# Transformer layer with a mixture of experts: expert counting inside the shared expert's loop, chunked store, early slot loads, more maxima before the first scores

## The edit

Four things. In shared, the matmuls that count the experts' tokens are issued at the loop's steps 10, 11 and 12 and not behind the loop; VectorE adds the results of two chunks of tokens, then makes the slots, then adds those of the other two, and each chunk's result is stored once it is there. In shared, too, the first three groups of slots for the routed stage are loaded, for all sequences but the last (whose slots are filled later), and counted on semaphores that outlive the stage. In attend eight more maxima are formed and reduced behind the first chunk's row and ahead of the first scores. In route the bias of the output projection is added by two matmuls of one row (a high and a low float16 half) into the projection's sum; GpSimd's sum is gone, and VectorE adds the input itself.

```diff
+NXG = 3
+
+FIRST, FILL, LIMIT, RATE, CARRY, SPREAD = 8, 8, 96, 1.35, 800, 1.4
...
     plan = []
     first = done[0] + FIRST
+
+    fill = range(first, first + FILL)
     over = 0.0
-    n = first
+    n = first + FILL
     for k, (c, j) in enumerate(steps):
 
         left = sum(map(reduce_time, range(n, len(units)))) / sum(map(step_time, range(k, len(steps))))
         plan.append((list(range(a, n)), [x for x in range(len(done)) if a < done[x] <= n]))
     assert n == len(units)
     first_rows = [c for c in range(len(done)) if done[c] <= first]
+    fill_rows = [c for c in range(len(done)) if first < done[c] <= first + FILL]
...
                 nc.gpsimd.memset(eps[:, :], EPS).then_inc(s_eps, 1)
-                for s in range(NT + 7):
-                    if s < NT:
-                        i = s
-                        if i % TPC == 0:
-                            pool.wait_ge(s_x[i // TPC], 16)
-                        nc.gpsimd.tensor_tensor(x1v[:, i, :], xin[:, i, :], b_o[:, :], ALU.add).then_inc(s_xb, 1)
-                    if s >= 7:
-                        i = s - 7
-                        pool.wait_ge(s_xh, i + 1)
-                        nc.gpsimd.tensor_tensor(x_hl[:, i, D:2 * D], x1v[:, i, :], x_hl[:, i, 0:D], ALU.subtract).then_inc(s_xl, 1)
+                for i in range(NT):
+                    pool.wait_ge(s_xh, i + 1)
+                    nc.gpsimd.tensor_tensor(x_hl[:, i, D:2 * D], x1v[:, i, :], x_hl[:, i, 0:D], ALU.subtract).then_inc(s_xl, 1)
...
+                for n in fill:
+                    maximum(n)
+                rows = fill_rows
                 for k, (c, j) in enumerate(steps):
...
+                for n in fill:
+                    reduce(n)
+                for c in fill_rows:
+                    rows(c)
                 for k, (c, j) in enumerate(steps):
...
+                        for half in range(2):
+                            nc.tensor.matmul(wp_[i % 2][:, 0:D], ones[0:1, :], b_hl[0:1, half, QKV:QKV + D], start=(half == 0), stop=False)
                         n = 0
                         for c in range(C):
                             for part, wh in ((ah, 0), (ah, 1), (al, 0)):
                                 mm = nc.tensor.matmul(wp_[i % 2][:, 0:D], part[i % 3][:, c * P:(c + 1) * P], wo_w[:, c, wh * D:(wh + 1) * D],
-                                                      start=(n == 0), stop=(n == 3 * C - 1))
+                                                      start=False, stop=(n == 3 * C - 1))
...
+                        if i % TPC == 0:
+                            dve.wait_ge(s_x[i // TPC], 16)
                         dve.wait_ge(s_w, i + 1)
-                        dve.wait_ge(s_xb, i + 1)
-                        nc.vector.tensor_tensor(x1v[:, i, :], wp_[i % 2][:, 0:D], x1v[:, i, :], ALU.add).then_inc(s_y1, 1)
+                        nc.vector.tensor_tensor(x1v[:, i, :], wp_[i % 2][:, 0:D], xin[:, i, :], ALU.add).then_inc(s_y1, 1)
...
+    COUNT = 2 * NS + SKEW
...
+                def counted():
+                    pe.wait_ge(s_chosen, 1)
+                    for i in range(NT):
+                        mm = nc.tensor.matmul(few[0:NE, 0:1], chosen[:, i * NE:(i + 1) * NE], ones[:, 0:1], start=(i == 0), stop=(i == NT - 1))
+                    mm.then_inc(s_count, 1)
+                    nc.tensor.matmul(pos[:, :], earlier[:, :], chosen[:, :], start=True, stop=False)
+                    for i in range(1, NT):
+                        nc.tensor.matmul(pos[:, i * NE:], ones[:, :], chosen[:, 0:(NT - i) * NE], start=False, stop=False)
+
+                def placed():
+                    pe.wait_ge(s_tiles, 1)
+                    nc.tensor.matmul(pos[:, :], tiles_b[:, :], below[:, :], start=False, stop=True).then_inc(s_pos, 1)
+                    nc.tensor.matmul(few[0:NE, 0:1], upto[:, :], tiles_b[:, 0:1], start=True, stop=True).then_inc(s_end, 1)
+
+                def numbered():
+                    pe.wait_ge(s_passed, 1)
+                    nc.tensor.matmul(few[0:NE, 0:TILES], ones[0:NE, 0:NE], passed[:, :], start=True, stop=True).then_inc(s_tile, 1)
+
                 for s in range(STEPS + SKEW):
+                    for at, part in ((COUNT, counted), (COUNT + 1, placed), (COUNT + 2, numbered)):
+                        if s == at:
+                            part()
...
-                for n in range(NC):
+                for n in range(2):
                     outputs(n)
...
+                for n in range(2, NC):
+                    outputs(n)
             @block.sync
             def _(sp):
-                sp.wait_ge(s_t2, 2 * NC)
-                sp.dma_start(acc_dram, x1[:, :]).then_inc(s_acc, 16)
-                sp.wait_ge(s_acc, 16)
+                if b:
+                    for g in range(NXG):
+                        sp.dma_start(groups(attn)[:, g, :, :], x_slots[g * CH:(g + 1) * CH, :].rearrange("(t p) c -> p t c", p=P)).then_inc(s_xr[g], 16)
+                for n in range(NC):
+                    sp.wait_ge(s_t2, 2 * (n + 1))
+                    sp.dma_start(acc_dram[:, n * TPC * D:(n + 1) * TPC * D], x1[:, n * TPC * D:(n + 1) * TPC * D]).then_inc(s_acc, 16)
+                sp.wait_ge(s_acc, 16 * NC)
         retire(S)
 
 
-def routed(nc, sb, pb, sems, retire, b, w_all, attn, x_row, slot, tile_e, x_slots, y_slots, acc, acc_dram, id16, out, s_sent, s_added):
+def groups(attn):
+    return attn[:, 0:NXG * TPC * XROW].rearrange("p (n t c) -> p n t c", n=NXG, t=TPC)
...
-                    if g < GROUPS:
+                    if g < GROUPS and (g >= NXG or b == B - 1):
                         if g >= NXG:
                             sp.wait_ge(s_tr, g - NXG + 1)
                             sp.wait_ge(s_wc, TPC * (g - NXG + 1))
-                        sp.dma_start(xg[:, g % NXG, :, :], x_slots[b % 2][g * CH:(g + 1) * CH, :].rearrange("(t p) c -> p t c", p=P)).then_inc(s_x[g % NXG], 16)
+                        sp.dma_start(xg[:, g % NXG, :, :], x_slots[b % 2][g * CH:(g + 1) * CH, :].rearrange("(t p) c -> p t c", p=P)).then_inc(s_xr[g % NXG], 16)
...
-                    pe.wait_ge(s_x[g % NXG], 16 * (g // NXG + 1))
+                    pe.wait_ge(s_xr[g % NXG], 16 * (counted[g % NXG] + g // NXG + 1))
...
```

More of the change, by code:

```diff
@@ L49 @@
 NYG = 12
-FIRST, LIMIT, RATE, CARRY, SPREAD = 8, 96, 1.35, 800, 1.4
+NXG = 3
+FIRST, FILL, LIMIT, RATE, CARRY, SPREAD = 8, 8, 96, 1.35, 800, 1.4
 VALUES = "values"
@@ L85, in sems @@
             return [named[n] for n in names]
+        s_xr = sems(ctx, *(f"rows{n}" for n in range(NXG)))
         s_sent, *s_added = sems(ctx, "sent", *(f"added{n}" for n in range(NT)))
@@ L94, in layer @@
         gate_w = sb("gate_w", [P, C, 2, NE], f16)
-        b_o = sb("b_o", [P, D], f32)
-        b_hl = sb("b_hl", [P, 2, QKV], f16)
+        b_hl = sb("b_hl", [P, 2, QKV + D], f16)
         b_e = sb("b_e", [P, NE], f32)
@@ L130, in layer @@
             s_stage = sb("s_stage", [P, C * (QKV + D + NE)], f32, st)
-            b_stage = sb("b_stage", [P, QKV], f32, st)
+            b_stage = sb("b_stage", [P, QKV + D], f32, st)
             steps_i = sb("steps_i", [NE, P + NT], i32, st)
@@ L135, in layer @@
                 st, "s_const", "s_small", "s_whi", "s_wlo", "s_one", "s_tri")
-            consts = [(b_o[:, :], bo),
-                      (b_e[:, :], ebias), (id32[:, :], eye32), (id16[:, :], eye16)]
+            consts = [(b_e[:, :], ebias), (id32[:, :], eye32), (id16[:, :], eye16)]
             consts += [(to[at:at + HALF, half, :], of[half * HALF:(half + 1) * HALF, :])
@@ L153, in _ @@
                 sp.dma_start(s_stage[:, go:go + C * NE], gate).then_inc(s_small, 16)
-                sp.dma_start(b_stage[:, :], bqkv).then_inc(s_small, 16)
+                sp.dma_start(b_stage[:, 0:QKV], bqkv).then_inc(s_small, 16)
+                sp.dma_start(b_stage[:, QKV:QKV + D], bo).then_inc(s_small, 16)
                 for dst, src in consts:
@@ L160, in _ @@
             def _(act):
-                act.wait_ge(s_small, 64)
+                act.wait_ge(s_small, 80)
                 for src, scale, hi, _lo in splits:
@@ L209, in layer @@
                     score = sb("score", [P, NT, NE], f32, ffn_ctx)
-                    route(nc, sb, pb, sems, retire, b, x, w_dram, w_all, attn, wo_w, b_o, gate_w, id32, id16, x1, x1t, x_hl, score)
+                    route(nc, sb, pb, sems, retire, b, x, w_dram, w_all, attn, wo_w, b_hl, ones, gate_w, id32, id16, x1, x1t, x_hl, score)
                     shared(nc, sb, pb, sems, retire, b, w_all, b_e, ones, earlier, upto, below, number, full,
-                           x1, x1t, x_row, score, slot[b % 2], tile_e[b % 2], acc_dram[b % 2])
+                           x1, x1t, x_row, score, slot[b % 2], tile_e[b % 2], acc_dram[b % 2], attn, x_slots[(b - 1) % 2], s_xr)
                 if b:
                     routed(nc, sb, pb, sems, retire, b - 1, w_all, attn, x_row, slot, tile_e[(b - 1) % 2], x_slots, y_slots,
-                           acc, acc_dram, id16, out, s_sent, s_added)
```

(41 more changed lines are left out.)

## The computation

```python
# x: (4, 2048, 256); 16 query heads of 16 in 4 groups; 32 experts of 128, 6 chosen per token; shared expert of 512
def attention(x):
    q, k, v = rope(x @ Wq + bq), rope(x @ Wk + bk), x @ Wv + bv     # k and v repeated for the 4 heads of a group
    s = where(causal, q @ k.T / 4, -inf)
    return softmax(s) @ v @ Wo + bo

x = layernorm(x + attention(x))
scores = sigmoid(x @ gate_w.T)
sc = scores + e_bias
# 8 groups of 4 experts: a group's score is the sum of its best 2; the best 4 groups stay
idx = top_k(where(group stays, sc, 0), 6)
w = 2.5 * scores[idx] / (scores[idx].sum() + 1e-20)
moe = sum over the 6 experts e of a token: w_e * (relu(x @ up_e.T) ** 2) @ down_e.T
shared = (relu(x @ shared_up.T) ** 2) @ shared_down.T
out = layernorm(x + moe + shared)
```

## The kernel as it stood

| | before |
|---|---|
| median time (3 runs) | 3296.02 us |
| profiled execution, time and span | 3296.3 us, 3294.2 us |
| TensorE, matmuls | 2608.8 us, 79% of the span |
| VectorE | 2413.4 us, 73% |
| ScalarE | 1893.8 us, 57% |
| GpSimd | 1500.0 us, 46% |
| mean granted clock of TensorE | 0.88 |
| VectorE in route, waiting for GpSimd's sum with the bias | 7.4 us in all |

### One profiled run, no edit

How to read it: one execution, slowest core, us unless ns; L and a number is a source line. 1 busy time by engine, 2 the same in 40 slices (tenths; PEclk the granted TensorE clock), 3 DMA queues, 4 the chain that set the end, 5 groups by cost and what they waited for, 6 DMA issues and landing times. The chain is left out here.

```text
span 3294.2 us, 66251 instructions
## 1 busy us (share of the span) xinstructions
PE 2608.8 (79%) x23180; PEld 1282.0 (39%) x23180; DVE 2413.4 (73%) x5824; ACT 1893.8 (57%) x3062; POOL 1500.0 (46%) x1463
## 2 busy tenths in 40 slices
PE   6899997789999777689999886768999977757700
PEld 3222234432223457542223356633222345646600
DVE  6799976579997547588998466777989764667734
ACT  4467784436777537644778645653677853656700
POOL 1244345312333367202555466511455546718866
PEclk9689998869999889867999898986999989989955
DMA  2323344100110339701222228921223233979953
GB/s 64 129 104 130 126 159 170 55 9 37 43 53 30 149 108 328 228 27 20 40 40 40 43 119 292 304 94 33 33 37 43 34 148 116 322 245 273 285 146 119
DMA packets 241547, 393.02 MB, mean 119 GB/s; under 512 B 20928, under 2 KB 207168, under 8 KB 238144
## 3 DMA queue, kind: packets, MB, share of 16 engines
q1 hardware_dynamic: 173056, 262.91, 23.7%
q0 software_dynamic: 68160, 125.88, 15.3%
HBM read 200.49 MB, written 187.70 MB: 118 GB/s over the span
## 5 line engine op out<-in xcount | busy, mean ns | idle before, releaser
L779 DVE TENSOR_REDUCE mxp<-mx 128x1 f32<-128x512 f32 (+3 forms) x2304 | 1371.7, 654 | 249.5 <-PE mx L582 149.8
L684 ACT ACTIVATE pt<-sc 128x1024 f32<-128x1024 f32 (+3 forms) x1280 | 1095.2, 896 | 534.5 <-PE sc L604 525.2
L578 PE MATMUL mx<-ks,qs 48*128 48x512 f16 (+3 forms) x2560 | 827.7, 383 | 57.3 <-DVE mxp L779 29.0
L604 PE MATMUL sc<-qs,ks 50*128 50x512 f16 (+3 forms) x2560 | 605.5, 364 | 53.5 <-ACT pt L684 36.0
L755 POOL TENSOR_SCALAR_AFFINE_SELECT pt<-pt 128x512 f32<-128x512 f32 x256 | 162.9, 636 | 1060.8 <-ACT pt L684 1060.3
L619 PE MATMUL pv<-pt,vs 128*32 128x512 f32 (+3 forms) x5120 | 639.8, 573 | 4.6 <-POOL pt L755 2.5
L578 PEld LDWEIGHTS mx<-ks,qs 48*128 48x128 f16 x2560 | 212.0, 96 | 701.6 <-DVE mxp L779 632.4
L1313 POOL DMA_INDIRECT x_slots<-x_row,slot x288 | 300.3, 1043 | 119.7 <-issue 108.7
L1343 DVE COPY wt<-w_all 128x1024 f16 x512 | 217.1, 434 | 183.4 <-issue 136.2
L740 POOL DMA_INDIRECT acc<-y_slots,slot x192 | 297.2, 1548 | 54.7 <-issue 51.8
L1245 PE MATMUL px<-id,attn 128*128 128x128 f16 x2048 | 145.1, 227 | 199.9 <-DVE xt L1359 103.4
(11 more groups left out here) (168 smaller groups left out, 3481.5 us busy)
## 6 DMA issues: line engine op xcount, KB each, us to landing
attn<-x_slots SPq DMA_DIRECT2D x128, 576.0 KB, 6.0
y_slots<-ys SPq DMA_DIRECT2D x128, 512.0 KB
x_slots<-empty SPq DMA_DIRECT2D x64, 576.0 KB, 4.9
w_all<-w_dram SPq DMA_DIRECT2D x16, 2304.0 KB, 19.8
w_dram<-w_out POOLq DMA_DIRECT2D x12, 768.0 KB, 3.9
xs<-xt SPq DMA_DIRECT2D x16, 512.0 KB, 4.1
xin<-x SPq DMA_DIRECT2D x16, 512.0 KB, 6.1
acc_dram<-x SPq DMA_DIRECT2D x4, 2048.0 KB, 6.2
```

Of the source, the lines that this page charges most:

```text
L578: mm = nc.tensor.matmul(mx[at % NMX][:, i * w:(i + 1) * w], qs[lo:lo + M_ROW, q0:q0 + P], ks[lo:lo + M_ROW, kcol(c) + c0:kcol(c) + c0 + w] ...
L604: mm = nc.tensor.matmul(sc[at % NSC][:, par, 0:CH - r], ks[lo:lo + M_ROW + 2, kcol(c) + j * P:kcol(c) + (j + 1) * P], qs[lo:lo + M_ROW + 2 ...
L684: nc.scalar.activation(pt[k % NP][:, 2 * pair:2 * pair + 2, r:CH], sc[at % NSC][:, :, 0:CH - r], ACT.Exp, scale=DH ** -0.5).then_inc(s_ex, 1)
L779: nc.vector.reduce_max(mxp[c % 2][:, piece, col:col + 2 * len(heads) - 1:2], mx[at % NMX][:, 0:len(heads) * w].rearrange("p (h w) -> p h w ...
```

## Timing with the edit

Faster: a run takes 1.1% less time than it did.

The changed kernel takes 3256.47 us (median of 6 runs, 3244.63 to 3261.18), the kernel before 3294.62 us (6 runs beside them). The ratio is 0.9892, interval 0.9874 to 0.9911: 36 us faster by the ratio, 1.1% (38 us between the two medians).

The account below looks back on a forecast made before the run. The prediction took TensorE and VectorE as nearly full in attend, VectorE as routed's bound and the store as setting shared's tail. Attend 11 + routed 7 - shared 4 + route 4 = 18 us gained, giving 3278 us, range 3262 to 3295.

Parts of the forecast that it names:

- what the hole is worth: In attend, ahead of the first scores: two thirds of the hole come back, 2.5 to 3 us a sequence, 11 us in all.
- The early load: At the start of routed: the copy of the transposed slots no longer waits 2.42 us, in three of four stages, 7 us.
- The counting in the shared loop: In shared: counting moves from the tail into the loop, lengthening it by 3 us; 1 us slower a sequence, 4 us.
- the tail: End of shared, set by the store: a quarter's store comes back some 2 us sooner, but starts behind a slower loop.
- The bias in route: In route: GpSimd's 0.7 us and VectorE's 7.4 us of waits go, two short matmuls fit TensorE's slack; 4 us gained.
- The strongest way to the other side: In attend: maxima delay first scores by 3 us, removal frees no bound engine, counting costs full time; 3302 us (slower: 0.04).

## Review

### Why the direction was right and the gain was twice the forecast

**The main cause.** Eight more maxima (a maximum is a unit of TensorE's scores and VectorE's reduction of it) now run while the first chunk's row of maxima goes through its DMA, where TensorE had idled 4.3 us and VectorE 6.1 us in each sequence. Without them, all else of the change kept, the kernel took 3289.2 us, ratio 0.9990 to the kernel before, against 0.9892 with them: 32 of the 36 us. In the traces attend, the stage in which they run, is 37.4 us shorter over the four sequences, of which 21.9 us lie in the steps of the first chunk of queries (steps 1 to 4) and 12.5 us in those of the second (steps 5 to 8).

**The step that failed: what the hole is worth.** The forecast took the 4.3 us of hole a sequence and let only two thirds of them come back, 11 us in all, since "the last steps hold no maxima"; the eight maxima brought 32 us, the share of the clock (next paragraph) among them. The right question was which step gets lighter. The plan takes all eight from one step, the fourth, where the maxima still missing for chunk 3's row are formed in one run, 22 units before and 14 after. ScalarE has next to nothing to do beside that run: it idled 7.41 and 5.21 us in it, now 3.33 and 3.96 us. Work taken from it shortens the stretch of steps 1 to 4: that fell from 21.8 to 16.1 us in three sequences and to 17.2 us in one, 0.71 us for each unit moved in the three, 5.5 us a sequence over all. With the eight placed ahead of the row's transposes, so that the hole stayed empty, the run was as short, but the first exponential (ScalarE's first work on scores) came 3.5 us later and the ratio was 0.9936. That is 14 us of the gain lost; its trace has 14.5 us of later starts, and also a clock that came back later in the steps of chunk 2 (9.3 us), against 4.2 us gained in those of chunk 1.

**The step that was missing: the clock.** The forecast counted nothing for the granted clock. The steps of chunk 2 take 13.1 or 11.0 us before and 9.0 us after, with the same 80 matmuls and TensorE nearly full: at a granted clock of 0.50 to 0.63 before (1.2 GHz most of the time), at 0.87 after. In the changed kernel the clock rose to 2.4 GHz 2.2 to 2.4 us after chunk 2's first exponential, in the kernel before 8 to 14 us after it. That is 12.5 us of the traces. The early return was seen only with the eight maxima: of the eight sequences profiled with them in the hole six took 9.0 us, of the 24 of the six kernels without just these eight in the hole none took under 10.8 us. They don't ensure it: the other two of the eight, with the same code of attend and 16.0 and 16.1 us in chunk 1's steps, took 11.5 and 12.9 us. So it isn't shown how many of the 12.5 us other executions of the changed kernel get, and some of them may be luck of this profile. What brings the return about is open. Nine matmuls without use in the hole (TensorE idle 0.29 us there and not 4.3) left the time at 3288.99 us and the stretch at 11.0 to 13.1 us. Four maxima in the hole, which leave a run of 18 units in step 4, had 10.9 to 13.1 us; twelve, with the hole full and a run of 10, had 10.9 to 13.1 us again. "TensorE: Matmul & The Clock Gate" of the Trainium skill, Part 1, says that TensorE is slowed by default and that activity releases it. By that rule the nine matmuls ought to help if anything; the trace with them shows 0.58 and 0.50 in the two stretches of the fourth sequence (0.50 to 0.58 and 0.50 to 0.63 in the kernel before), so here activity of that kind in that place wasn't what was lacking.

**The early load: right for the first copy.** Forecast: the first copy of the transposed slots 2.42 us sooner in three stages, 7 us. It came 1.64, 2.34 and 2.38 us sooner, 6.4 us. With the loads put back the ratio is 0.9911 against 0.9892, 6 us, with intervals that overlap; that the whole program gains these 6 us fits, but isn't shown.

**The counting in the shared loop: wrong sign, small.** Forecast: the loop 3 us longer and the tail 2 us shorter a sequence, 4 us lost in all. The loop's last matmul comes 2.6 to 3.6 us later, 2.8 us in the fourth sequence. The tail there, from the last store's issue to the next stage, fell from 7.1 to 3.5 us: the store of the whole landed 6.2 us after its issue, that of a quarter lands after 2.6 us, and no counting follows. The stages are 2.3 us shorter in all. The term that was mis-sized is the tail.

**The bias in route: wrong sign.** The forecast let the two bias matmuls vanish in TensorE's slack and took 4 us off for GpSimd's sum. The first sum did come 0.5 to 1.1 us sooner in three of the four sequences. But the clock is at 1.2 GHz for the first tiles, where the pair costs 0.60 us a tile, and the transposes behind it come later by that. ScalarE waits for them, then loads its table for the square root (1.28 us), and VectorE stands idle for it: its wait there rose from 0.6 to 5.1 us in all. The 7.4 us of waits for GpSimd that were to go became 8.4 us of waits for TensorE and the input's DMA. By the fourth tile route is 0.9 to 1.6 us behind, and it stays so: 5.1 us lost in all and not 4 won. This miss and that of the shared loop, 9 and 6 us with opposite signs, nearly cancel, which is luck.

**The strongest way to the other side** was that the eight maxima delay the first scores by 3 us. They don't: the first exponential starts at 17.0 us with them and at 17.0 to 17.5 us without. Nor is it so that their removal later frees no engine, as the 5.5 us a sequence in chunk 1's steps show. With twelve maxima in the hole the first exponential does start later, at 19.1 us.

### What to carry to other kernels

Work that is moved into a hole can be worth more or less than the length of the hole; it is worth what the place it leaves was costing: look up which step gets lighter and whether another engine idles through it. Here it left a run in which ScalarE waited 12.6 us, and a hole of 4.3 us a sequence became a gain of 8 us a sequence by the times. Fill the hole and stop: four maxima gave 0.9962, eight 0.9892 and twelve 0.9950, though part of these differences is the clock's. An operation that is added where TensorE has slack in the mean isn't free at a stage's start, where the clock is low and the other engines wait for the first results.

### What the runs showed of the hardware that was not expected

- The granted clock decides 2 to 4 us of each sequence's steps 5 to 8: the same 80 matmuls took 8.33 us of TensorE at 0.87, 10.41 us at 0.63 and 12.51 us at 0.50.
- Filling an idle stretch of 4.3 us with matmuls that nobody reads did not raise the clock behind it (0.58 and 0.50).
- TensorE can be nearly full and stay at the lower clock: in two sequences of the kernel before it was busy for 21.5 of the 21.8 us of chunk 1's steps at a granted clock of 0.50 throughout.
- With the same code of attend and chunk 1's steps within 0.1 us of each other in length, the clock rose 9.2, 2.3, 12.4 and 2.4 us after chunk 2's first exponential in the four sequences of one execution (the kernel with the early loads put back).
- Stages with the same code differ between kernels with the clock's changes: project, over the four sequences, took 231.6 to 243.1 us in the eight profiles. A stage's difference between two single traces under some 10 us can be that.
- Matmuls of one row and of 128 rows take the same time at 256 columns: 292 and 301 ns in the mean, and a pair of either takes 0.60 and 0.61 us at 1.2 GHz.
